# Ten weight transfers per layer, residual sums on TensorE, and normal form, copies and weight casts on ScalarE

### Which function is being tuned?

```python
# attention: 16 heads of 64, windows of 32 tokens that also see the window before
x = shift_tokens(x)                     # half of the features come from the token before
q, k, v = split(x @ Wqkv)
q, k = l2norm(q) * q_scale, l2norm(k) * k_scale
q, k = rotary(q) * scale, rotary(k) / scale
y = x + local_attention(q, k, v) @ Wo
# feed-forward: DIM_INNER = 341
y = shift_tokens(y)
xn = (y - mean) / sqrt(var + 1e-5) * ln_g + ln_b
a, gate = split(xn @ W1 + b1)
x = y + (a * gelu(gate)) @ W2 + b2
```

### What was edited?

The host lays out the weights so that a quad's q and k weights, the V weights, the two scales, Wo, W1, W2 and all feed-forward columns are one transfer each; a layer takes ten transfers (four quads and six others) where it took 24, one in a slot, spread over the slots of the units. The two halves of a rotary table are multiplied in two instructions, so that the swapped scales need not be loaded. The sum of Wo's product with X, and of the down product with Y, is made on TensorE by a product with the identity into the same PSUM bank; ScalarE copies the result to Y and X. The normal form of the feed-forward's input moves from VectorE (subtract, multiply) to ScalarE (scale and bias, with a small VectorE instruction for the bias), and the casts of the weights of layers 1 to 5 from VectorE to ScalarE. The floor under the squared norms moves from VectorE to GpSimd. ScalarE's order in a slot changes: the squares come first, the chunk's third gelu moves from slot 3 to slot 4, and the exponentials of slot 3 move behind it.

```diff
...
-        NKV, NCONST, NATTN, NFFN = 4, 8, 7, 6 + 2 * CH
+        NKV, NCONST, NFFN = 4, 8, 3
         NSET = 5
         WARM_UP = 10
-        ATTENTION_AT, FEED_FORWARD_AT, QUADS_AT = 6, 15, 17
+        WV_AT, SCALES_AT, WO_AT, QUADS_AT, FEED_FORWARD_AT = 3, 5, 9, (8, 11, 16, 19), (13, 14, 15)
...
-            def load_quads(l):
-                for j in range(QUADS):
-
-                    if l > 0:
-                        sp.wait_ge(w_split, (l - 1) * PIECES + (j + 1) * 2)
-                    sp.dma_start(wqk[:, j], Wqkv[l].rearrange(
-                        "p (s j n) -> p j s n", s=3, j=QUADS)[:, j, 0:2]).then_inc(wqk_in[j], 16)
+            def load_quad(l, j):
+                if l > 0:
+                    sp.wait_ge(w_split, (l - 1) * PIECES + (j + 1) * 2)
+                sp.dma_start(wqk[:, j], Wqk[l, j]).then_inc(wqk_in[j], 16)
+
+            def load_wv(l):
                 wait(sp, v_done, (l - 1) * UL)
-                sp.dma_start(wv[:, l % 2], Wqkv[l].rearrange(
-                    "p (s j n) -> p s j n", s=3, j=QUADS)[:, 2]).then_inc(wv_in[l % 2], 16)
-
-            def load_attention(l):
+                sp.dma_start(wv[:, l % 2], Wv[l]).then_inc(wv_in[l % 2], 16)
+
+            def load_scales(l):
+                wait(sp, tables_set, (l - 1) * TILES)
+                sp.dma_start(scales[:, l % 2], qk_scale[l:l + 1].broadcast_to([P, 2, DH])).then_inc(scales_in[l % 2], 16)
+
+            def load_wo(l):
                 wait(sp, y_done, (l - 1) * TILES)
-                wait(sp, tables_set, (l - 1) * TILES)
-                for dst, src in (
-                    (wo[:, l % 2], Wo[l].rearrange("(c p) n -> p c n", p=P)),
-                    (scales[:, l % 2, 0, 0, :], row(q_scale[l], DH)),
-                    (scales[:, l % 2, 1, 0, :], row(k_scale[l], DH)),
-
-                    (scales[:, l % 2, 0, 1, 0:HALF], row(q_scale[l, HALF:DH], HALF)),
-                    (scales[:, l % 2, 0, 1, HALF:DH], row(q_scale[l, 0:HALF], HALF)),
-                    (scales[:, l % 2, 1, 1, 0:HALF], row(k_scale[l, HALF:DH], HALF)),
-                    (scales[:, l % 2, 1, 1, HALF:DH], row(k_scale[l, 0:HALF], HALF)),
-                ):
-                    sp.dma_start(dst, src).then_inc(attn_in[l % 2], 16)
-
-            def load_feed_forward(l):
+                sp.dma_start(wo[:, l % 2], Wo[l].rearrange("(c p) n -> p c n", p=P)).then_inc(wo_in[l % 2], 16)
+
+            def load_feed_forward(l, n):
                 wait(sp, x_ready, (l - 1) * NCH)
-                for dst, src in (
-                    (w1[:, l % 2], W1[l]),
-                    (w2[:, l % 2, 0:CH - 1, :], W2[l, 0:(CH - 1) * P, :].rearrange("(c p) n -> p c n", p=P)),
-                    (w2[0:HCH[-1][1], l % 2, CH - 1, :], W2[l, (CH - 1) * P:HID, :]),
-                    (fcols[:, l % 2, 0:1], col(ln_g[l])), (fcols[:, l % 2, 1:2], col(ln_b[l])),
-                    (fcols[:, l % 2, 2:3], col(b2[l])),
-                ):
-                    sp.dma_start(dst, src).then_inc(ffn_in[l % 2], 16)
-                for side in range(2):
-                    for c, (c0, cn) in enumerate(HCH):
-                        k = 3 + side * CH + c
-                        sp.dma_start(fcols[0:cn, l % 2, k:k + 1],
-                                     col(b1[l, side * HID + c0:side * HID + c0 + cn])).then_inc(ffn_in[l % 2], 16)
+                dst, src = ((w1[:, l % 2], W1[l]), (w2[:, l % 2], W2[l]), (fcols[:, l % 2], ffn_cols[l]))[n]
+                sp.dma_start(dst, src).then_inc(ffn_in[l % 2], 16)
...
-            load_quads(0)
-            load_attention(0)
-            load_feed_forward(0)
-            load_quads(1)
+            for j in range(QUADS):
+                load_quad(0, j)
+            load_scales(0)
+            load_wv(0)
+            load_wo(0)
+            for j in range(QUADS):
+                load_quad(1, j)
+            for n in range(NFFN):
+                load_feed_forward(0, n)
             sp.wait_ge(memory_set, NSET)
...
                 l, m = u // UL + 1, u % UL
                 if l < DEPTH:
-                    if m == ATTENTION_AT:
-                        load_attention(l)
-                    if m == FEED_FORWARD_AT:
-                        load_feed_forward(l)
-                    if m == QUADS_AT and l + 1 < DEPTH:
-                        load_quads(l + 1)
+                    if m == WV_AT:
+                        load_wv(l)
+                    if m == SCALES_AT:
+                        load_scales(l)
+                    if m == WO_AT:
+                        load_wo(l)
+                    if m in FEED_FORWARD_AT:
+                        load_feed_forward(l, FEED_FORWARD_AT.index(m))
+                    if m in QUADS_AT and l + 1 < DEPTH:
+                        load_quad(l + 1, QUADS_AT.index(m))
...
-            def round_weights(l, j, s):
-
-                dve.wait_ge(wqk_in[j], (l + 1) * 16)
-                wait(dve, proj_done, (l - 1) * UL)
-                dve.tensor_copy(wqk_hi[:, l % 2, j, s], wqk[:, j, s]).then_inc(w_high, 1)
+            def round_weights(j, s):
+                dve.wait_ge(wqk_in[j], 16)
+                dve.tensor_copy(wqk_hi[:, 0, j, s], wqk[:, j, s]).then_inc(w_high, 1)
             def make_table(l, t):
-                dve.wait_ge(attn_in[l % 2], (l // 2 + 1) * NATTN * 16)
-                dve.tensor_tensor(tables[:, l % 2, t], rotary_sb[:, t], scales[:, l % 2], ALU.mult).then_inc(tables_set, 1)
+                dve.wait_ge(scales_in[l % 2], (l // 2 + 1) * 16)
+
+                dve.tensor_tensor(tables[:, l % 2, t, :, 0, :], rotary_sb[:, t, :, 0, :], scales[:, l % 2], ALU.mult)
+                dve.tensor_tensor(tables[:, l % 2, t, :, 1, :].rearrange("p s (a d) -> p s a d", a=2),
+                                  rotary_sb[:, t, :, 1, :].rearrange("p s (a d) -> p s a d", a=2),
+                                  scales[:, l % 2].rearrange("p s (a d) -> p s a d", a=2)[:, :, ::-1], ALU.mult).then_inc(tables_set, 1)
...
-            def normalize(f):
+            def shift_of(f):
                 _, tiles = chunk_columns(f)
                 dve.wait_ge(frs_done, f + 1)
-                for i in range(tiles):
-                    last = dve.tensor_scalar(fnorm[:, i, :], f_ps(f)[0][:, i * P:(i + 1) * P],
-                                             fmv[:, i, 0:1], frs[:, i:i + 1], ALU.subtract, ALU.mult)
-                last.then_inc(fnorm_done, 1)
+                dve.scalar_tensor_tensor(out=fshift[:, 0:tiles], in0=fmv[:, 0:tiles, 0], scalar=-1.0, in1=frs[:, 0:tiles],
+                                         op0=ALU.mult, op1=ALU.mult).then_inc(fshift_done, 1)
...
-            def residual(f):
-                l, (c, tiles) = f // NCH, chunk_columns(f)
-                n = tiles * P
-                dve.wait_ge(down_done, f + 1)
-                for side in range(2):
-                    rows = slice(64 * side, 64 * side + 64)
-                    last = dve.scalar_tensor_tensor(
-                        out=X[rows, WIN + c + side:WIN + c + side + n], in0=f_ps(f)[1][rows, 0:n],
-                        scalar=fcols[rows, l % 2, 2:3], in1=Y[rows, c + side:c + side + n],
-                        op0=ALU.add, op1=ALU.add)
-                last.then_inc(x_ready, 1)
...
-            def write_y(u):
-
-                g = u // QUADS
-                c = g % TILES * P
-                dve.wait_ge(y_done, g + 1)
-                dve.tensor_tensor(Y[0:64, c:c + P], Y_PS[0:64, 0:P], X[0:64, WIN + c:WIN + c + P], ALU.add)
-                dve.tensor_tensor(Y[64:128, c + 1:c + 1 + P], Y_PS[64:128, 0:P],
-                                  X[64:128, WIN + c + 1:WIN + c + 1 + P], ALU.add).then_inc(y_written, 1)
...
             def sum_squares(u):
                 dve.wait_ge(square_done, u + 1)
+                wait(dve, floor_done, u - ROT_RING + 1)
                 dve.tensor_reduce(sumsq[:, u % ROT_RING, 0, :], square[:], AX.X, ALU.add).then_inc(ssq_done, 1)
-                dve.wait_ge(ssq_done, u + 1)
-                dve.tensor_scalar(sumsq[:, u % ROT_RING, 1, :], sumsq[:, u % ROT_RING, 0, :], 1e-24, None,
-                                  ALU.max).then_inc(floor_done, 1)
...
-                if (u := unit(n, YW_LAG)) is not None and u % QUADS == QUADS - 1 and u < UNITS - 1:
-                    write_y(u)
...
                     result_stats(0)
-                if (f := chunk(n, 4)) is not None:
-                    residual(f)
-                    if f % NCH == 0 and f // NCH < DEPTH - 1:
-                        dve.wait_ge(x_ready, f + 1)
-                        clear_seam()
+                if (f := chunk(n, 4)) is not None and f % NCH == 0 and f // NCH < DEPTH - 1:
+                    dve.wait_ge(x_ready, f + 1)
+                    clear_seam()
...
                 if (f := chunk(n, 3)) is not None:
                     gated(f, 0)
-                    if unit(n, Y_LAG) == UNITS - 1:
-                        write_y(UNITS - 1)
                     gated(f, 1)
...
```

(110 more changed lines are left out.)

### What did one profiled run look like?

How to read it: one execution, slowest core, us unless ns; L and a number is a source line. 1 busy time by engine, 2 the same in 40 slices (tenths; PEclk the granted TensorE clock), 3 DMA queues, 4 the chain that set the end, 5 groups by cost and what they waited for, 6 DMA issues and landing times. The chain is left out here.

```text
span 698.9 us, 30198 instructions; the slowest of 8 cores (678.8 to 698.9 us)
## 1 busy us (share of the span) xinstructions
PE 572.8 (82%) x12120; PEld 443.0 (63%) x12120; DVE 593.1 (85%) x1699; ACT 377.9 (54%) x971; POOL 463.6 (66%) x451
## 2 busy tenths in 40 slices
PE   6247877998868988898978878988888998997974
PEld 6125656776656766676756666766666777676753
DVE  4478969999959999999979989989979999998845
ACT  1214534665545565665645655656555666675641
POOL 1229957877658776687856677866668877576701
PEclk9757989999989999999999999999999999999996
DMA  5523544475325455444464434455434453333310
GB/s 180 151 76 70 105 86 90 97 174 105 81 61 109 104 146 119 96 97 92 91 162 95 97 82 92 97 158 114 88 84 92 97 110 80 80 87 89 76 42 20
DMA packets 130926, 69.38 MB, mean 99 GB/s; under 512 B 19686, under 2 KB 128996, under 8 KB 130788
## 3 DMA queue, kind: packets, MB, share of 16 engines
q1 hardware_dynamic: 130788, 67.45, 43.1%
HBM read 50.98 MB, written 16.44 MB: 96 GB/s over the span
## 5 line engine op out<-in xcount | busy, mean ns | idle before, releaser
L780 POOL TENSOR_TENSOR rnorm<-sumsq,half_neg 128x8 f32<-128x8 f32 x120 | 199.8, 1665 | 39.4 <-DVE sumsq L670 38.5
L785 POOL TENSOR_TENSOR rot_memory<-rot_memory,rnorm 128x512 f32<-128x512 f32 x120 | 125.6, 1047 | 9.4
L987 PE MATMUL bank<-wqk_hi,xw 128*128 128x512 f32 x240 | 110.3, 460 | 22.5 <-DVE rot_memory L664 11.7
L777 POOL TENSOR_TENSOR rot_memory<-rot_memory 128x256 f32<-128x256 f32 x120 | 89.7, 747 | 40.2 <-DVE rot_memory L657 40.2
L864 ACT ACTIVATE oT<-bank 128x256 f32<-128x256 f32 x120 | 45.9, 382 | 123.7 <-PE bank L1126 122.7
L880 ACT ACTIVATE square<-bank 128x512 f32<-128x512 f32 x120 | 71.7, 597 | 66.6 <-PE bank L987 66.0
L655 DVE TENSOR_TENSOR rot_memory<-bank,tables 128x512 f32<-128x512 f32 x120 | 82.5, 687 | 8.8 <-ACT square L880 6.9
L1137 PE MATMUL bank<-oT,wo 128*128 128x128 f32 x480 | 75.8, 282 | 16.6 <-DVE Y L609 16.3
L1060 PE MATMUL bank<-wv,X 128*128 128x256 f32 x240 | 81.4, 421 | 8.5 <-issue 6.5
L1077 PE MATMUL bank<-ident,rot_memory 128*128 128x128 f32 x480 | 75.8, 282 | 8.5 <-POOL rot_memory L785 7.7
L668 DVE TENSOR_REDUCE sumsq<-square 128x8 f32<-128x512 f32 x120 | 81.1, 676 | 0.0
(11 more groups left out here) (107 smaller groups left out, 1288.1 us busy)
## 6 DMA issues: line engine op xcount, KB each, us to landing
vs_memory<-v_by_token SPq DMA_DIRECT2D x240, 130.0 KB, 3.7
v_by_token<-raw SPq DMA_DIRECT2D x120, 130.0 KB
wqk<-in_Wqkv SPq DMA_DIRECT2D x24, 256.0 KB, 7.2
wv<-in_Wqkv SPq DMA_DIRECT2D x6, 512.0 KB, 7.1
wo<-in_Wo SPq DMA_DIRECT2D x6, 512.0 KB, 5.8
w<-in_W SPq DMA_DIRECT2D x6, 341.0 KB
w<-in_W SPq DMA_DIRECT2D x6, 128.0 KB
rotary_sb<-in_rotary SPq DMA_DIRECT2D x1, 640.0 KB, 7.3
```

The lines of the kernel that those rows point to most:

```text
L777: pool.tensor_tensor(k_cos, k_cos, k_sin, ALU.add).then_inc(ksum_done, 1)
L780: pool.tensor_tensor(rnorm[:, u % NORM_RING, :], sumsq[:, r, 1, :], half_neg[:, 0:2 * QH], ALU.pow).then_inc(rnorm_done, 1)
L785: pool.tensor_tensor(rot[:, r, 0], rot[:, r, 0], rnorm[:, u % NORM_RING, :, None].broadcast_to([P, 2 * QH, DH]), ALU.mult).then_inc(scaled ...
L987: last = pe.matmul(dst, xw[:, g % 2, part, :], w[:, l % 2, j].rearrange("p a n -> p (a n)"), start=(i == 0), stop=(i == 2))
```

### What were the times without the change?

| | |
|---|---|
| median of 3 runs | 703.05 us |
| profiled execution | 700.76 us |
| span of the profiled core (core 4, slowest of 8) | 698.9 us |
| spans of the 8 cores | 678.8 to 698.9 us |
| TensorE matmul (PE) busy | 572.8 us (82%) |
| TensorE weight load (PEld) busy | 443.0 us (63%) |
| VectorE (DVE) busy | 593.1 us (85%) |
| GpSimd (POOL) busy | 463.6 us (66%) |
| ScalarE (ACT) busy | 377.9 us (54%) |
| DMA, mean | 99 GB/s |

### What happened to the run time?

Slower: a run takes 5.8% more time than it did.

The changed kernel takes 740.62 us (735.86 to 743.44, 4 runs). Against the kernel before the ratio is 1.058, 95% interval 1.049 to 1.068: it is slower, by some 41 us of 703 us (the plain difference to the two runs listed beside it that count, 702.93 and 703.05 us, is 38 us). In all comparisons executions disturbed by a slower clock on a die are left out.

A forecast was written before the change was run, and what follows sets the result against it. The prediction took VectorE and TensorE to bind together, VectorE longer around the chunks. Gains of 40 (VectorE's relief), 15 (V stalls) and 5 us (earlier loads), less 27 for ScalarE's order, made 33 us: about 670 us, range 640 to 698.

The forecast's parts named there:

- The stalls: ScalarE's new order, with a later Gelu table load and third gelu, holds TensorE about 1.5 us per chunk, 27 us in all.
- The 40 us from VectorE's relief: Around the feed-forward chunks TensorE becomes the longer engine, so only some 40 us of the work taken off VectorE can show.
- the 83 that it moved: Floor, casts, sums into X and Y and normal forms leave VectorE, less about 7 us given back: roughly 83 us.
- The residual sum: 96 small identity products on TensorE were to add 20 to 35 us, at the 282 ns of a transpose.
- The 15 us from stalls of V: VectorE's 20.0 us idle behind the product with V, read as late V transfers, would vanish and give perhaps 15 us.
- The start: At the start of the kernel, earlier first loads were to give 5 us.
- The other side: Strongest slower case: stalls of 3 us a chunk, 54 us, relief of 35 only, V stalls staying; near 722 us; slower 0.1.

### Why was the prediction wrong?

A slot is the stretch from one unit's squares to the next unit's; a chunk is the feed-forward over one or two tiles, 18 in all, and its last three slots are called chunk slots: nine of the twenty slots of a layer.

**Main cause.** The kernel became some 41 us slower (ratio 1.058) because ScalarE's new order puts a chunk's gelus behind the squares of a unit. With all three gelus at their old places and all else of the change kept it took 699.15 us, ratio to before 1.007 (0.999 to 1.016); with the new order alone, added to the kernel before, one run took 736.27 us where the kernel before took 691.66 to 699.00. Most of it is the third gelu: put back by itself, it gave about 29 us. The down product needs its result, and it now comes after the next unit's projection, squares and two copies to Y.

**The stalls were seen, but at 27 us.** The prediction put the new order at about 1.5 us per chunk. By the ratios it cost 36 us of the run. In the profiled executions it cost 64.23 - 56.17 = 8.1 us per layer in the chunk slots, 2.7 us per chunk; the other slots gave 0.9 us of it back, which leaves 43 us over six layers. The wait alone was longer than foreseen: TensorE waited 35.2 us for the third gated product, 2.0 us per chunk. The rest that was missing is the clock: behind a wait of 2.14 us TensorE's granted clock was 0.50 for 3.4 us, and the down product took 2.79 and not 1.56 us. With TensorE kept busy in the wait by six unused products, the clock stayed at 1.00 and the kernel took 18 us less. The Trainium skill, "TensorE: Matmul & The Clock Gate", Part 1, says that a gate halves the engine's clock by how busy it has lately been; the stretches at 1.00 and 0.50 agree. The clock is part of the price in the changed kernel and not the whole: with the order alone, in the kernel before, about the same loss came with 52 spells of half clock over the eight cores, where the changed kernel has 107 and the kernel before 24.

**The 40 us from VectorE's relief were the larger error, and the step that failed.** The prediction took VectorE for the longer engine around the chunks and let 40 us of the 83 that it moved show. VectorE lost 69 us of busy time. With the gelus at their old places, all that the prediction counted as gain was in the kernel (40 us of relief, 15 for V, 5 for the start), and its ratio of 1.007 shows no gain, with some 16 us of the residual sum (next paragraph) against it. What was wrong is where VectorE had a lead. In the chunk slots it was busy for 47.61 us per layer and TensorE for 46.97, so there was next to nothing to give back; VectorE lost 9.2 us there, and the slots grew from 52.00 to 56.17 us. In the other eleven slots VectorE was busy for 46.26 and TensorE for 43.01 us; VectorE lost 2.45 us, and the slots fell from 48.54 to 46.50 us, 12 us over six layers. There TensorE is the limit now: in the first two slots of a layer it is busy for 3.66 of 3.66 us, before 3.80 of 4.17. Even the busy times of the whole middle stretch, 90.85 beside 85.45 us in 100, promised no more than 5.4 us per 100, some 33 us over the six layers.

**The residual sum was priced as work, not as a chain.** The prediction counted the identity products as 20 to 35 us on TensorE. They measured 28 us (13.1, 11.6 and 3.6 us by shape), as it said. But the sum into X stands in a chunk's last slot, where TensorE is not full (busy for 4.65 of 5.42 us with all gelus at their old places) and where one thing follows another: the down product, the sum, the copy by ScalarE and then the seam or the window on VectorE, and the rotation waits at the end. With the third gelu at its old place the rotation started 4.02 us after the start of the down product, before 3.19. Putting the sum into X back on VectorE as well gave some 16 us (ratio 1.017 to 0.994); the products' own time is part of that chain, and no run separates the two. These 16 us are 2.7 of the 4.2 us per layer by which the chunk slots stay longer with all gelus back; no run explains the other 1.5 us.

**The 15 us from stalls of V were a misread row.** VectorE's wait behind the product with V was taken for late transfers of V. In the changed kernel, with the bursts of small loads gone, that wait is 40.9 us, not 20.0: it holds all the time in which VectorE waits for a TensorE that is behind. Late transfers there were: the longest load of V took 11.3 us from issue to landing before, and 6.0 us in the changed kernel. But TensorE's own idle time ahead of that product, with no engine to blame, fell only from 12.4 to 6.1 us; that 6 us is the most that such stalls can have given back.

**The start was right.** The first squares come at 37.5 us and not 44.1; the prediction gave 5 us for earlier loads.

**The other side was named.** The prediction's way to a slower kernel was stalls of 54 us with a relief of 35, at 722 us, and had a chance of 0.1. The mechanism was in it, the sizes were not: the order cost 36 us, the relief that showed was 12 us, and the chain of the residual sum, some 16 us, stood nowhere. Not tried: the change with all gelus and the sum into X at their old places together.

### What carries over to other kernels?

When work moves to an engine with spare time, its place in that engine's list matters more than its price: write down, for each result that another engine waits for, what now stands ahead of it, and which chain runs through it. Read a relieved engine's lead over the next busiest one slot by slot, since more than that lead it did not give back here: 12 us in slots where it led by 3.3 us per layer, and none where it led by 0.6. And price a new wait of TensorE by what follows it too, since the products behind the wait may run at half the clock.

### What did the runs show of the hardware?

A wait of 2.14 us was followed by half the clock. In the changed kernel TensorE was busy for 6.22 of the 7.00 us up to 352.0, then for 0.86 of 3.00 us, with the wait in it; from 355.0 to 358.4 us its granted clock was 0.50, while it was busy all the time. In the kernel before, with 0.16 us at that place, it stayed at 1.00. Not every such wait ended so: over the eight cores there are 107 spells at half the clock for 144 chunks, and 24 in the kernel before. Six cheap unused products in the wait gave 18 us, though taking the wait away gave more (29 us).

A switch of ScalarE's table cost 1.28 us and little else: in the kernel before a gelu ended at 345.87 us, the load ran from 345.89, and the exponentials began at 347.18 us. The Trainium skill, "ScalarE: Activation LUTs", "What ACT_TABLE_LOAD costs", gives about 1283 ns for the load, which the rows match (1283), and about 1380 ns more for a drain, which this stretch does not show; here the measurement decides.
